# Spreading B and C by TensorE and fitting the key and output products between the state sums of a Mamba-attention-experts decoder layer

## The chip, the cores and the metric

One Trainium2 chip, eight NeuronCores. Each core handles one sequence of 128 tokens of the batch of eight, with the same program and the same weights; the cores exchange nothing. The metric is device time in microseconds of the slowest core. TensorE is called PE below, VectorE DVE, ScalarE ACT, GpSimd POOL, and SyncE, which issues all DMAs, SP.

## The reference, cut to what matters

```python
# hidden 512, inner 1024, 16 states, 32 dt ranks, sequence 128
proj = layernorm(x) @ W_in.T; xs, gate = proj[..., :1024], proj[..., 1024:]
u = silu(causal_conv4(xs))
ts, B, C = split(u @ W_x.T, 32, 16, 16); each divided by its own rms
dt = softplus(ts @ W_dt.T + b_dt)
for t in range(128):                      # state: 1024 x 16
    state = state * exp(dt[t][:, None] * A) + (dt[t] * u[t])[:, None] * B[t][None, :]
    y[t] = state @ C[t]
x = x + ((y + u * D) * silu(gate)) @ W_out.T
x = x + attention(layernorm(x), ctx)      # 32 query heads, 8 key/value heads of 128, causal
x = x + experts(layernorm(x))             # 64 experts of rank 8, top 16
```

## The kernel before

The program is written by hand for each engine, and semaphores alone order the engines against each other. The inner dimension of 1024 is cut into NC = 8 chunks of 128 partitions, the 16 states into PARTS = 4 parts of four. A step q = 4c + j treats chunk c and part j for all 128 tokens at once, as 512 columns; there are 32 steps. Up to the recurrence PE computes the projection (`in_x`), B, C and the dt ranks (`ssm_part`), the argument of softplus (`dt_part`, four units k of two chunks each) and the gate projection (`in_gate`). DVE normalises the 64 rows of dt ranks, B and C into the tile `ssm` and raises `ssm_ok`.

B and C are then rows of 128 tokens on single partitions, but every step needs them on all 128 partitions. SP writes them to DRAM (`bc_rows`) and reads them back eight times with a broadcast of 256 KB each, a part of B or of C per DMA, into `bbc` and `cbc` (L270). Softplus runs over ACT (`softplus_exp`, `softplus_ln`), DVE (`softplus_one`, `softplus_err`, `softplus_max`, `softplus_sum`) and POOL (`softplus_err` of the odd units) and ends in `dt` with `dt_ok`.

A step needs the decay exp(dt A), which ACT writes into one of four PSUM banks (`decay`, L549, four activations), and dt u B, which POOL writes into `dbu` (L376 for steps 1 to 3, then L390 for two steps at a time; DVE makes step 0 itself, L793). DVE scans over the tokens (`states`, L808) and multiplies by C (`times_c`, L821); for eight steps that multiplication is POOL's (L364). In those steps the scan writes to `ch`, not to a bank. PE adds up the four states of a step and the four parts of a chunk with the identity as stationary operand (`state_sums`, L1133 and L1140). DVE multiplies the sum by the gate (`gated`, L832), and PE multiplies by `w_out` (`out_part`, L1154). DVE adds the result to the residual (L876, here called the **end of the recurrence**), after which come layer norm, attention and experts.

Before the first state sum, PE's queue holds the keys, `project_keys(0)` and `project_keys(1)` (L1025 with `ctx_sb`): two banks of four heads, for which `w_k` arrives in three DMAs, the last two behind the broadcasts or around them on SP. ACT copies the two banks out with `keys_copy`, after the decays of steps 4 and 6.

## Time and profile before

| | us |
|---|---|
| median of 3 runs | 185.28 (184.92 to 186.42) |
| profiled execution, its own time | 187.2 |
| its span on the slowest core (core 4) | 185.1 |
| spans of the eight cores in it | 179.4 to 185.1 |
| PE busy | 163.1 |
| POOL busy | 118.3 |
| ACT busy | 109.0 |
| DVE busy | 108.4 |

The profile holds one execution, with the events of all eight cores. Each core's times count from its own first instruction. A view is of core 4, the slowest, unless another core is named. In the instruction views an entry in square brackets is the idle time of the engine just before that instruction and what ended it. PE instructions of float32 operands appear twice in the trace, so "x16" stands for eight matmuls of the program.

### The profile page before, as it was taken

Reading aid. Unit: us, or ns where it says so; the run is one execution under the profiler, and the core shown is the slowest. Engines: PE = TensorE matmul, PEld = TensorE weight load, DVE = VectorE, ACT = ScalarE, POOL = GpSimd, SP = SyncE. Lnnn points to the kernel's source line nnn. Section 1 sums busy time; section 2 is a strip of 40 time slices with the busy share of each in tenths; the row PEclk is TensorE's granted clock in tenths of the full one; section 3 lists DMA queues with packets and bytes.
Section 4 is the critical chain, followed back from the end, with each engine's and each line's share of the span. In section 5 each row is a group of like instructions: output and inputs, shape, how many; then the busy total and the mean of one; then the engine's idle time right before and its main releaser. Section 6 shows DMA issues by size and latency. Waiting matters only on the chain.

```text
span 185.1 us, 3169 instructions; the slowest of 8 cores (179.4 to 185.1 us)
## 1 busy us (share of the span) xinstructions
PE 163.1 (88%) x1123; PEld 145.1 (78%) x1123; DVE 108.4 (59%) x224; ACT 109.0 (59%) x303; POOL 118.3 (64%) x90
## 2 busy tenths in 40 slices
PE   5299999642799988799999897999999999999994
PEld 5199899542798876577774897999999898978893
DVE  1417637599969999999945034142423414274663
ACT  2515778345288669779702773967668394854230
POOL 5001317296799899998520389598879969649110
PEclk9858999978589999999999999999999999999999
DMA  3799938999999999920002591029385550000001
GB/s 75 216 338 321 333 112 126 247 230 236 342 335 350 319 347 333 421 119 7 0 0 64 189 423 71 0 44 412 117 336 207 250 227 5 0 0 0 0 4 57
DMA packets 7053, 33.37 MB, mean 180 GB/s; under 512 B 925, under 2 KB 1597, under 8 KB 4350
## 3 DMA queue, kind: packets, MB, share of 16 engines
q1 hardware_dynamic: 7038, 33.18, 54.6%
q8 instruction: 9, 0.15, 0.3%
q14 instruction: 6, 0.05, 0.1%
HBM read 32.89 MB, written 0.28 MB: 179 GB/s over the span
## 4 chain that ended last, share of the span: by engine, by line
PE 60%; DMA 13%; POOL 9%; issue 7%; SPq 4%; DVE 4%; ACT 3%; DVEq 0%; POOLq 0%; ACTq 0%
PE bank L1025 22%; DMA w_kv<-in_w_k 7%; POOL dbu L390 6%; PE bank L1017 5%; PE bank L1019 5%; PE bank L1018 5%; PE bank L1140 4%; PE bank L1183 4%; DMA w_big<-in_w_x_in 4%; PE bank L1117 3%; SPq L270 3%; PE bank L1192 2%; POOL ch L364 2%; PE bank L1154 1%; PE bank L1053 1%
## 5 line engine op out<-in xcount | busy, mean ns | idle before, releaser
L409 POOL TENSOR_TENSOR w_big_lo<-w_big,wd_hi 128x2048 fp32r<-128x2048 f32 (+1 forms) x9 | 36.8, 4094 | 15.7 <-ACT wd_hi L610 15.7
L1140 PEld LDWEIGHTS bank<-ch,ident 128*128 128x128 f32 x256 | 31.4, 196 | 8.6 <-DVE ch L821 5.2
L1140 PE MATMUL bank<-ch,ident 128*128 128x128 f32 x256 | 33.8, 283 | 2.9 <-DVE ch L821 1.9
L390 POOL TENSOR_TENSOR dbu<-dtu,bbc 128x1024 f32<-128x1024 f32 x14 | 33.1, 2368 | 2.8 <-DVE dtu L861 2.5
L1025 PEld LDWEIGHTS bank<-xt,wq_sb 128*128 128x128 f32 x256 | 29.7, 192 | 1.1 <-issue 0.6
L1025 PE MATMUL bank<-xt,wq_sb 128*128 128x128 f32 x256 | 30.1, 275 | 0.3 <-ACT xt L465 0.3
L808 DVE TENSOR_TENSOR_SCAN bank<-bank,dbu 128x512 f32<-128x512 f32 x24 | 28.9, 1223 | 2.1 <-ACT bank L549 2.0
L549 ACT ACTIVATE bank<-dt,na 128x127 f32<-128x127 f32 x68 | 21.0, 356 | 5.5 <-DVE bank L787 5.5
L549 ACT ACTIVATE bank<-bank,na 128x127 f32<-128x127 f32 x60 | 16.6, 345 | 11.8 <-DVE bank L787 11.7
L602 ACT ACTIVATE pr<-sm,nmx 128x128 f32<-128x128 f32 x32 | 12.5, 391 | 16.0 <-DVE nmx L890 16.0
L1025 PE MATMUL bank<-ctx_sb,w_kv 128*128 128x128 f32 x64 | 11.0, 347 | 8.5 <-DMA w_kv<-in_w_k 4.3
L1025 PEld LDWEIGHTS bank<-ctx_sb,w_kv 128*128 128x128 f32 x64 | 10.4, 256 | 8.9 <-DMA w_kv<-in_w_k 4.5
L821 DVE TENSOR_TENSOR ch<-bank,cbc 128x512 f32<-128x512 f32 x24 | 16.6, 694 | 0.0
L610 ACT ACTIVATE wd_hi<-w_big 128x2048 fp32r<-128x2048 f32 x8 | 15.2, 1904 | 0.0
L900 DVE TENSOR_TENSOR pt_lo<-bank,pt_hi 128x512 fp32r<-128x512 f32 (+1 forms) x9 | 5.7, 631 | 16.2 <-ACT pt_hi L622 16.2
L1017 PE MATMUL bank<-wd_hi,at_hi 128*128 128x512 f32 (+1 forms) x36 | 14.3, 398 | 0.0
L1019 PE MATMUL bank<-w_big_lo,at_hi 128*128 128x512 f32 (+1 forms) x36 | 13.3, 370 | 0.0
L1018 PE MATMUL bank<-wd_hi,at_lo 128*128 128x512 f32 (+1 forms) x36 | 13.3, 370 | 0.0
L886 DVE TENSOR_TENSOR sm<-bank,mask 128x512 f32<-128x512 f32 (+1 forms) x9 | 5.7, 632 | 12.6 <-PE bank L1183 12.6
L335 POOL TENSOR_TENSOR ud<-u,cst_sb 128x256 f32<-128x256 f32 x4 | 2.5, 615 | 16.2 <-ACT u L483 16.2
L1025 PE MATMUL bank<-xt,w_big 128*128 128x128 f32 x64 | 10.0, 335 | 2.6 <-DMA w_big<-in_w_x_in 2.6
L1025 PEld LDWEIGHTS bank<-xt,w_big 128*128 128x128 f32 x64 | 9.9, 249 | 2.9 <-DMA w_big<-in_w_x_in 2.9
(153 smaller groups left out, 311.9 us busy)
## 6 DMA issues: line engine op xcount, KB each, us to landing
w_big<-in_w_d SPq DMA_DIRECT2D x8, 1024.0 KB, 13.2
wq_sb<-in_w_q SPq DMA_DIRECT2D x8, 1024.0 KB, 15.8
w_big<-in_w_x_in SPq DMA_DIRECT2D x4, 512.0 KB, 8.5
w_big<-in_w_gate SPq DMA_DIRECT2D x4, 512.0 KB, 12.9
wo_sb<-in_w_out SPq DMA_DIRECT2D x1, 2048.0 KB, 19.3
w_kv<-in_w_v SPq DMA_DIRECT2D x1, 2048.0 KB, 29.5
w_kv<-in_w_k SPq DMA_DIRECT2D x1, 1024.0 KB, 16.5
w_kv<-in_w_k SPq DMA_DIRECT2D x2, 512.0 KB, 10.1
```

Of the source, the lines that this page charges most:

```text
L390: nc.gpsimd.tensor_tensor(dbu[:, i % DBU_SLOTS, :].rearrange("p (n t) -> p n t", n=2 * PART), dtu[:, c, None, :].broadcast_to([P, 2 * PART ...
L409: nc.gpsimd.tensor_tensor(wd_lo[:, s, heads], wd_sb[:, s, heads], wd_hi[:, g % WD_HI_SLOTS, heads].bitcast(F32), ALU.subtract).then_inc(wd ...
L549: last = act(bank[q % 4][:, SEQ * n + 1:SEQ * (n + 1)], source, ACT.Exp, scale=na[:, c, PART * j + n:PART * j + n + 1])
L602: last = act(pr[:, g % 2, j, :], sm[:, g % 2, j, :], ACT.Exp, bias=nmx[:, g % 2, j:j + 1], accum_out=psum_row[:, g % 2, j:j + 1])
L610: act(wd_hi[:, g % WD_HI_SLOTS], wd_sb[:, g % WD_SLOTS], ACT.Copy).then_inc(wd_hi_ok, 1)
L808: nc.vector.tensor_tensor_scan(to, bank[q % 4], dbu[:, q // 2 % DBU_SLOTS, COLS * (q % 2):COLS * (q % 2 + 1)], 0.0, ALU.mult, ALU.add).the ...
L821: nc.vector.tensor_tensor(ch[:, q % CH_SLOTS, :], bank[q % 4], cbc[:, PART * j:PART * (j + 1), :].rearrange("p n t -> p (n t)"), ALU.mult) ...
L1017: mm(to, w_hi, m_hi, start=first, stop=False)
L1018: mm(to, w_lo, m_hi, start=False, stop=False)
L1019: return mm(to, w_hi, m_lo, start=False, stop=last)
L1025: ins = mm(to, w(k), m(k), start=k == 0, stop=k == KT - 1)
L1140: ins = mm(to, ident[:, :], ch[:, q % CH_SLOTS, SEQ * n:SEQ * (n + 1)], start=False, stop=q % PARTS == PARTS - 1 and n == PART - 1)
```

## The change

Parts 0 and 1 of B and part 0 of C no longer go through DRAM. `spread_rows` on PE multiplies `ssm` by a column of the identity that is broadcast to 128 columns, which copies one row to all partitions: four matmuls for each part, twelve in all, into banks 6, 4 and 5. `rows_copy` on ACT copies the banks to `bbc` and `cbc`. DVE reads B's part 0 for step 0 directly from its bank and computes dt u of chunk 0 itself. The other five parts are still broadcast by DMA, in the order B2, C1, B3, C2, C3.

On ACT softplus of unit 0 stands ahead of the sigmoid of gate unit 0, which moves behind the decays of steps 4 to 6. On DVE the softplus work of units 2 and 3 moves behind the first and second scan, and sums 1 to 3 behind scans 3, 5 and 6. All of `softplus_err(3)` moves from POOL to DVE, and `silu_gates(0)` on POOL moves from ahead of the recurrence into it. The keys become four pairs of heads in one bank (`key_pair`); they stand between the state sums, after step 1 and after chunks 0, 1 and 2, and `w_k` arrives in four DMAs. The first products with `w_out` stand later (`OUT_AFTER`), for which `y` has four slots in place of two.

On DVE around the first scan (bank0 to bank3 are the decays, `bank1,wq_sb` is `softplus_max` of unit 1, `conv<-bank` the copy of gate columns), before:

```order
L747 TENSOR_SCALAR conv<-bank7 128x256
L793 TENSOR_TENSOR dbu<-dtu,bbc 128x512
L768 SCALAR_TENSOR_TENSOR wq_sb<-bank2,wq_sb 128x256
L808 SCALAR_TENSOR_TENSOR bank0<-bank0,dbu 128x512
L787 MEMSET bank2 128x4
L768 SCALAR_TENSOR_TENSOR wq_sb<-bank3,wq_sb 128x256
L775 TENSOR_TENSOR dt<-dt,wq_sb 128x256
L787 MEMSET bank3 128x4
L808 SCALAR_TENSOR_TENSOR bank1<-bank1,dbu 128x512
L747 TENSOR_SCALAR conv<-bank5 128x512
L821 TENSOR_TENSOR ch<-bank0,cbc 128x512
```

and now, from the sum of unit 0 on:

```order
L821 TENSOR_TENSOR dtu<-dt,u 128x128
L824 TENSOR_TENSOR dbu<-dtu,bank6 128x512
L797 SCALAR_TENSOR_TENSOR wq_sb<-bank1,wq_sb 128x256
L816 MEMSET bank1 128x4
L840 SCALAR_TENSOR_TENSOR bank0<-bank0,dbu 128x512
L783 TENSOR_SCALAR wq_sb<-wq_sb 128x256
L788 SCALAR_TENSOR_TENSOR wq_sb<-wq_sb 128x256
L797 SCALAR_TENSOR_TENSOR wq_sb<-bank2,wq_sb 128x256
L816 MEMSET bank2 128x4
L840 SCALAR_TENSOR_TENSOR bank1<-bank1,dbu 128x512
L783 TENSOR_SCALAR wq_sb<-wq_sb 128x256
L788 SCALAR_TENSOR_TENSOR wq_sb<-wq_sb 128x256
```

Step 0 takes B from bank 6, and the work on units 2 and 3, which stood ahead of the first scan, has moved behind it.

On PE from the softplus arguments to the sums of chunk 1, before:

```order
L1069 MATMUL bank3<-ssm,wdt_sb 128x128 x2
L1053 MATMUL bank7<-xt,w_big 128x128 x4
L1053 MATMUL bank5<-xt,w_big 128x128 x16
L1025 MATMUL bank7<-ctx_sb,w_kv 128x128 x16
L1025 MATMUL bank5<-ctx_sb,w_kv 128x128 x16
L1133 MATMUL bank6<-ud,ident 128x128
L1140 MATMUL bank6<-ch,ident 128x128 x16
```

and now:

```order
L1107 MATMUL bank3<-ssm,wdt_sb 128x128 x2
L1137 MATMUL bank6<-ssm,ident 128x128 x4
L1137 MATMUL bank4<-ssm,ident 128x128 x4
L1137 MATMUL bank5<-ssm,ident 128x128 x4
L1091 MATMUL bank7<-xt,w_big 128x128 x4
L1091 MATMUL bank5<-xt,w_big 128x128 x16
L1190 MATMUL bank6<-ud,ident 128x128
L1197 MATMUL bank6<-ch,ident 128x128 x8
L1063 MATMUL bank7<-ctx_sb,w_kv 128x128 x8
L1197 MATMUL bank6<-ch,ident 128x128 x8
L1063 MATMUL bank7<-ctx_sb,w_kv 128x128 x8
```

The keys no longer stand ahead of the sums, and twelve matmuls stand ahead of the gate chunks.

On PE in chunk 4 (bank 6 takes its sum), before:

```order
L1140 MATMUL bank6<-ch,ident 128x128 x12
L1154 MATMUL bank7<-wo_sb,y 128x512
L1140 MATMUL bank6<-ch,ident 128x128 x4
```

and now:

```order
L1197 MATMUL bank6<-ch,ident 128x128 x4
L1213 MATMUL bank7<-wo_sb,y 128x512
L1197 MATMUL bank6<-ch,ident 128x128 x8
L1213 MATMUL bank7<-wo_sb,y 128x512
L1197 MATMUL bank6<-ch,ident 128x128 x4
L1174 MATMUL bank4<-w_kv,ctx_sb 128x512
```

Chunk 4 has one output product more, and the first product for the values.

```diff
--- before.py
+++ after.py
...
+KEY_PAIRS = G // 2
+Y_SLOTS = 4
+OUT_AFTER = (12, 16, 18, 20, 22, 26)
+VALUES_AFTER = (19, 23, 24, 27)
+B_ROWS, C_ROWS = 0, 1
+SPREAD = ((B_ROWS, 0), (B_ROWS, 1), (C_ROWS, 0))
+LOADED = ((B_ROWS, 2), (C_ROWS, 1), (B_ROWS, 3), (C_ROWS, 2), (C_ROWS, 3))
...
-            y = sb("y", [P, 2, SEQ], sc)
+            y = sb("y", [P, Y_SLOTS, SEQ], sc)
+        rows_full, rows_ok, dtu0_ok = sem("rows_full"), sem("rows_ok"), sem("dtu0_ok")
...
-        k_bank, v_bank = [bank[7], bank[5]], [bank[4], bank[5]]
+        rows_bank = [bank[6], bank[4], bank[5]]
+        k_bank, v_bank = bank[7], [bank[4], bank[5]]
...
-            eng.dma_start(wk_sb[:, 0:G // 2], w_k[0]).then_inc(wk_in[0], 16)
+            eng.dma_start(wk_sb[:, 0:2], w_k[0, :, 0:2]).then_inc(wk_in[0], 16)
...
-            eng.dma_start(wk_sb[:, G // 2:3 * G // 4], w_k[1, :, 0:G // 4]).then_inc(wk_in[1], 16)
+            eng.dma_start(wk_sb[:, 2:4], w_k[0, :, 2:4]).then_inc(wk_in[1], 16)
...
-            for is_c, j in ((0, 0), (0, 1), (0, 2), (1, 0), (0, 3), (1, 1), (1, 2), (1, 3)):
+            for is_c, j in LOADED:
...
-            eng.dma_start(wk_sb[:, 3 * G // 4:G], w_k[1, :, G // 4:]).then_inc(wk_in[2], 16)
+            for p in (2, 3):
+                eng.dma_start(wk_sb[:, 2 * p:2 * (p + 1)], w_k[1, :, 2 * p - 4:2 * p - 2]).then_inc(wk_in[p], 16)
...
             def dt_times_u(k):
-                cols = slice(UNIT * k, UNIT * (k + 1))
+                cols = slice(max(UNIT * k, 1), UNIT * (k + 1))
...
-                eng.wait_ge(c_in[j], 16)
+                if j:
+                    eng.wait_ge(c_in[j], 16)
...
-            silu_gates(0)
...
-            softplus_err(3)
-            eng.wait_ge(dtu_ok, 1)
+            eng.wait_ge(dtu0_ok, 1)
             for q in range(1, PARTS):
-                eng.wait_ge(b_in[q], 16)
+                if q == 1:
+                    eng.wait_ge(rows_ok, 1)
+                else:
+                    eng.wait_ge(b_in[q], 16)
...
-            eng.wait_ge(b_in[0], 16)
+            eng.wait_ge(rows_ok, len(SPREAD))
...
+                if i == 4:
+                    silu_gates(0)
...
             def dt_to_psum(k):
...
+                if k == 0:
+                    eng.wait_ge(rows_ok, len(SPREAD))
...
-                elif j == 0 or q == 1:
+                elif j == 0:
...
-                source = dt[:, c, 1:] if q == 0 or q >= STEPS // 2 else dt_bank[:, SEQ * (c % 4) + 1:SEQ * (c % 4 + 1)]
+                source = dt[:, c, 1:] if q < PARTS or q >= STEPS // 2 else dt_bank[:, SEQ * (c % 4) + 1:SEQ * (c % 4 + 1)]
...
             def keys_copy(k):
-                eng.wait_ge(k_full, k + 1)
-                act(kt_sb[:, G // 2 * k:G // 2 * (k + 1), :].rearrange("p g t -> p (g t)"), k_bank[k],
+                eng.wait_ge(k_full, 2 * (k + 1))
+                act(kt_sb[:, G // 2 * k:G // 2 * (k + 1), :].rearrange("p g t -> p (g t)"), k_bank,
...
+            def rows_copy(i):
+                eng.wait_ge(rows_full, i + 1)
+                is_c, j = SPREAD[i]
+                act((cbc if is_c else bbc)[:, PART * j:PART * (j + 1), :].rearrange("p n t -> p (n t)"), rows_bank[i],
+                    ACT.Copy).then_inc(rows_ok, 1)
...
-            for stage in range(3):
-                sigmoid(0, stage)
...
-            softplus_exp(3)
...
+            rows_copy(1)
+            decay(1)
+            softplus_exp(3)
+            rows_copy(2)
+            decay(2)
+            softplus_ln(1)
+            decay(3)
+            rows_copy(0)
...
-            decay(1)
-            softplus_ln(1)
-            softplus_ln(2)
-            softplus_ln(3)
-            for q in range(2, STEPS):
+            for q in range(PARTS, STEPS):
...
+                if q < PARTS + 3:
+                    sigmoid(0, q - PARTS)
...
-                if q == 2:
+                if q == 4:
+                    softplus_ln(2)
+                    softplus_ln(3)
+                if q == 6:
...
-                if q == 4:
-                    keys_copy(0)
-                if q == 6:
-                    keys_copy(1)
+                if q in (8, 16):
+                    keys_copy(q // 8 - 1)
...
             def dbu_first():
...
-                eng.wait_ge(dtu_ok, 1)
-                eng.wait_ge(b_in[0], 16)
+                eng.wait_ge(dt_ok, 1)
+                nc.vector.tensor_tensor(dtu[:, 0, :], dt[:, 0, :], u[:, 0, :], ALU.mult).then_inc(dtu0_ok, 1)
+                eng.wait_ge(dtu0_ok, 1)
+                eng.wait_ge(rows_full, 1)
...
-                                        dtu[:, 0, None, :].broadcast_to([P, PART, SEQ]), bbc[:, 0:PART, :],
+                                        dtu[:, 0, None, :].broadcast_to([P, PART, SEQ]),
+                                        rows_bank[0].rearrange("p (n t) -> p n t", n=PART),
...
             def states(q):
...
-                if q < PARTS:
+                if q == 0:
+                    eng.wait_ge(rows_ok, 2)
+                elif q < PARTS:
...
-                if c >= 2:
-                    eng.wait_ge(y_free, c - 1)
-                nc.vector.tensor_tensor(y[:, c % 2, :], y_bank[c % 2][:, 0:SEQ], sg[:, c, :], ALU.mult).then_inc(y_ok, 1)
+                if c >= Y_SLOTS:
+                    eng.wait_ge(y_free, c - Y_SLOTS + 1)
+                nc.vector.tensor_tensor(y[:, c % Y_SLOTS, :], y_bank[c % 2][:, 0:SEQ], sg[:, c, :], ALU.mult).then_inc(y_ok, 1)
...
+            zero_first(0)
...
-            softplus_one(2)
-            zero_first(0)
-            softplus_err(2)
+            dbu_first()
...
-            softplus_one(3)
...
-            gates(1)
-            dbu_first()
-            softplus_max(2)
             for q in range(STEPS):
...
+                    softplus_one(2)
+                    softplus_err(2)
+                    softplus_max(2)
...
+                if q == 1:
+                    softplus_one(3)
+                    softplus_err(3)
...
+                    zero_first(3)
+                if q == 2:
+                    gates(1)
+                if q == 3:
+                    gates(2)
...
-                    zero_first(3)
-                if q == 1:
-                    gates(2)
-                if q in (2, 3):
-                    softplus_sum(q)
+                if q in (5, 6):
+                    softplus_sum(q - 3)
...
+                    eng.wait_ge(dt_ok, 2)
...
+            def spread_rows(i):
+                is_c, j = SPREAD[i]
+                if i == 2:
+                    eng.wait_ge(graw_ok, 1)
+                for n in range(PART):
+                    row = RDT + NS * is_c + PART * j + n
+                    ins = mm(rows_bank[i][:, SEQ * n:SEQ * (n + 1)], ident[0:SSM, row:row + 1].broadcast_to([SSM, P]),
+                             ssm[0:SSM, :], start=True, stop=True)
+                ins.then_inc(rows_full, 1)
             for k in range(UNITS):
...
-            for c in range(3, NC):
+            for i in range(len(SPREAD)):
+                spread_rows(i)
+            in_gate(3)
+            eng.wait_ge(rows_ok, 2)
+            for c in range(4, NC):
...
-            def project_keys(k):
-                if k == 0:
+            def key_pair(p):
+                if p == 0:
...
-                eng.wait_ge(graw_ok, k + 2)
-                for t in range(G // 2):
-                    if k == 0 or t % 2 == 0:
-                        eng.wait_ge(wk_in[k + (k and t // 2)], 16)
-                    ins = over_k(k_bank[k][:, SEQ * t:SEQ * (t + 1)], lambda q: wk_sb[:, G // 2 * k + t, q, :],
+                    eng.wait_ge(graw_ok, 2)
+                elif p == 2:
+                    eng.wait_ge(k_ok, 1)
+                eng.wait_ge(wk_in[p], 16)
+                for t in range(2):
+                    at = 2 * (p % 2) + t
+                    ins = over_k(k_bank[:, SEQ * at:SEQ * (at + 1)], lambda q: wk_sb[:, 2 * p + t, q, :],
...
-                    eng.wait_ge(ssm_ok, 1)
+                    eng.wait_ge(rows_ok, len(SPREAD))
...
-                    eng.wait_ge(k_ok, 2)
+                    eng.wait_ge(graw_ok, 3)
...
-                    if 0 < c < NC - 1 and q % PARTS == PARTS - 2:
-                        out_part(c - 1)
-                    if NC // 2 < c < NC - 1 and q % PARTS in (0, PARTS - 1):
-                        project_values(0, 2 * (c - NC // 2 - 1) + q % PARTS // (PARTS - 1))
+                    if q in OUT_AFTER:
+                        out_part(OUT_AFTER.index(q))
+                    if q in VALUES_AFTER:
+                        project_values(0, VALUES_AFTER.index(q))
+                    if q == 1:
+                        key_pair(0)
...
             def out_part(c):
...
-                    eng.wait_ge(k_ok, 1)
+                    eng.wait_ge(k_ok, 2)
...
-                ins = mm(o_bank, y[:, c % 2, :], wo_sb[:, c, :], start=c == 0, stop=c == NC - 1)
+                ins = mm(o_bank, y[:, c % Y_SLOTS, :], wo_sb[:, c, :], start=c == 0, stop=c == NC - 1)
...
-            for k in range(2):
-                project_keys(k)
             for c in range(NC):
...
+                if c < KEY_PAIRS - 1:
+                    key_pair(c + 1)
```

## Rows read from the trace of the kernel before

**Rows 1.** Cores: span and mean granted TensorE clock

```profile
core 4: 185.1 us, clock 0.954
core 5: 179.4 us, clock 1.000
```

**Rows 2.** Timeline of DVE, core 4: start us, us, operation

```profile
24.75 0.27 DVE L753 TENSOR_TENSOR ssm<-bank,rms_r 64x128 f32<-64x128 f32 x1
...
34.44 0.69 DVE L793 TENSOR_TENSOR dbu<-dtu,bbc 128x512 f32<-128x512 f32 x1 [3.00 <-DMA bbc<-bc_rows]
...
35.38 1.22 DVE L808 TENSOR_TENSOR_SCAN bank<-bank,dbu 128x512 f32<-128x512 f32 x1
36.53 0.42 DVE L768 SCALAR_TENSOR_TENSOR wq_sb<-bank,wq_sb 128x256 f32<-128x256 f32 x1
...
52.72 1.23 DVE L808 TENSOR_TENSOR_SCAN bank<-bank,dbu 128x512 f32<-128x512 f32 x1 [1.98 <-ACT bank L549]
...
54.47 1.21 DVE L808 TENSOR_TENSOR_SCAN ch<-bank,dbu 128x512 f32<-128x512 f32 x1
...
97.73 0.69 DVE L876 TENSOR_TENSOR xres<-xres,bank 128x512 f32<-128x512 f32 x1 [1.43 <-PE bank L1154]
```

**Rows 3.** The chain that ended last, core 4: start us, us, what

```profile
33.62 13.60 DMA w_kv<-in_w_k
```

**Rows 4.** Timeline of PE, core 4

```profile
25.17 2.02 PE L1069 MATMUL bank<-ssm,wdt_sb 65*128 65x128 f32 x16
...
31.54 3.81 PE L1025 MATMUL bank<-ctx_sb,w_kv 128*128 128x128 f32 x32
...
47.27 3.78 PE L1025 MATMUL bank<-ctx_sb,w_kv 128*128 128x128 f32 x16 [4.34 <-DMA w_kv<-in_w_k]
```

**Rows 5.** Timeline of DVE, core 5

```profile
24.38 0.27 DVE L753 TENSOR_TENSOR ssm<-bank,rms_r 64x128 f32<-64x128 f32 x1
26.56 0.29 DVE L757 TENSOR_SCALAR wq_sb<-wq_sb 128x256 f32<-128x256 f32 x1 [1.91 <-ACT wq_sb L506]
...
27.95 0.61 DVE L775 TENSOR_TENSOR dt<-dt,wq_sb 128x256 f32<-128x256 f32 x1
...
32.19 1.22 DVE L808 TENSOR_TENSOR_SCAN bank<-bank,dbu 128x512 f32<-128x512 f32 x1
...
37.45 1.56 DVE L775 TENSOR_TENSOR dt<-dt,wq_sb 128x256 f32<-128x256 f32 x1
...
48.77 1.22 DVE L808 TENSOR_TENSOR_SCAN ch<-bank,dbu 128x512 f32<-128x512 f32 x1
...
62.12 1.22 DVE L808 TENSOR_TENSOR_SCAN ch<-bank,dbu 128x512 f32<-128x512 f32 x1
...
91.96 0.69 DVE L876 TENSOR_TENSOR xres<-xres,bank 128x512 f32<-128x512 f32 x1 [1.43 <-PE bank L1154]
```

**Rows 6.** Timeline of ACT, core 5

```profile
25.72 0.37 ACT L504 ACTIVATE wq_sb<-bank 128x256 f32<-128x256 f32 x1
...
29.48 1.24 ACT L549 ACTIVATE bank<-dt,na 128x127 f32<-128x127 f32 x4 [0.48 <-DVE bank L787]
```

**Rows 7.** Timeline of POOL, core 5

```profile
32.48 3.95 POOL L376 TENSOR_TENSOR dbu<-dtu,bbc 128x512 f32<-128x512 f32 x3
36.39 4.84 POOL L390 TENSOR_TENSOR dbu<-dtu,bbc 128x1024 f32<-128x1024 f32 x2
43.74 2.35 POOL L390 TENSOR_TENSOR dbu<-dtu,bbc 128x1024 f32<-128x1024 f32 x1 [2.51 <-DVE dtu L861]
```

**Rows 8.** Timeline of POOL, core 4

```profile
36.17 3.89 POOL L376 TENSOR_TENSOR dbu<-dtu,bbc 128x512 f32<-128x512 f32 x3 [3.62 <-DMA bbc<-bc_rows]
```

**Rows 9.** Timeline of PE, core 5, the last chunk

```profile
86.37 3.83 PE L1140 MATMUL bank<-ch,ident 128*128 128x128 f32 x32
90.04 1.88 PE L1154 MATMUL bank<-wo_sb,y 128*128 128x512 f32 x4
```

**Rows 10.** Windows, core 4: stretch, length, busy us of PE, PEld, DVE, ACT, POOL, granted clock, DMA share, GB/s

```profile
46.00:51.00 5.00, 3.73 (x17) 3.73 (x18) 4.74 (x8) 1.46 (x6) 3.64 (x3) 0.50 0.99 333
```

More of the change, by code:

```diff
@@ L172, in bass_decoder @@
         win_in, gate_in = sems("win_in", WIN_DMAS), sems("gate_in", WIN_DMAS)
-        wk_in, wv_in = sems("wk_in", 3), sem("wv_in")
+        wk_in, wv_in = sems("wk_in", KEY_PAIRS), sem("wv_in")
         wq_in, wd_in = sems("wq_in", WQ_SLOTS), sems("wd_in", WD_SLOTS)
@@ L765, in softplus_max @@
             def softplus_max(k):
-                eng.wait_ge(err_odd if k % 2 else err_even, k // 2 + 1)
+                if k == 1:
+                    eng.wait_ge(err_odd, 1)
+                else:
+                    eng.wait_ge(err_even, max(k, 1))
                 nc.vector.scalar_tensor_tensor(out=sp[:, k, :], in0=z_bank[k], scalar=0.0, in1=sp[:, k, :],
```

## Prediction

> **What bounds the kernel now.** I first read the spans of the eight cores [rows 1]: they do the same work, yet core 5 ends 5.7 us before core 4, which sets the time. So the question is what core 5 is spared. The timelines of DVE on both cores [rows 2, 5] answer it when each is counted from the moment at which B and C are ready, the end of L753: 25.02 us on core 4 and 24.65 us on core 5. All times with a plus sign below count from there.
>
> | | core 4 | core 5 |
> |---|---|---|
> | first scan | +10.36 | +7.54 |
> | scan 8 (the second that writes `ch`) | +29.45 | +24.12 |
> | end of the recurrence, L876 | +72.71 | +67.31 |
> | from L876 to the end of the span | 87.4 | 87.4 |
>
> From scan 8 to L876 core 4 takes 43.26 us and core 5 43.19, and behind L876 both take 87.4. The difference lies wholly between +0 and scan 8, in three places. The first broadcast of B lands at 34.44, and DVE has waited 3.00 us for it [rows 2]. The last part of `w_k` is issued at 33.62 and takes 13.60 us [rows 3]; PE stands 4.34 us before it, with all state sums behind it in its queue [rows 4], ACT's `keys_copy` waits for PE, and DVE waits 1.98 us for the decay behind that copy [rows 2]. The rest is sums on DVE.
>
> On core 5 none of this costs much, and DVE has no idle row there from the first scan to scan 8. From there a chunk takes (62.12 - 48.77) / 2 = 6.67 us [rows 5]. A scan occupies 1.15 us to the next start (36.53 - 35.38, [rows 2]), four of them 4.6, so about 0.6 us are left for each of the three products and less for the rest. **DVE bounds the recurrence**, and a wait that the change removes is worth something only until DVE is busy throughout. Core 5 is thus nearly the floor, and the slowest core can fall to about that level.
>
> **The change up to the first scan.** Softplus of unit 0 stood behind the sigmoid and began at 25.72, +1.07 [rows 6]. Its argument is ready earlier: PE begins 0.15 us behind +0 and spends 2.02 / 4 = 0.5 us on a unit [rows 4], with the way to ACT about +0.85. That gives 0.2 to 0.25 us: the sum of unit 0, which ended at 27.95 + 0.61 = +3.91 [rows 5], ends at about +3.65. Then DVE makes dt u of one chunk (0.3 to 0.5, between the 0.29 and 0.61 of rows 5), `dbu` from the bank (0.69), and `softplus_max(1)` (0.33 to 0.42). The first scan starts at **+5.4**. What it needs is there: the rows of B0 after 2.02 + 8 x 0.126 us on PE, +3.2; `decay(0)` takes 1.24 [rows 6] from +3.7.
>
> The twelve spreading matmuls cost PE 24 x 0.126 = 3.0 us and wait ahead of the gate chunks, which end at +11.9 in place of 31.54, +6.5. The last gate copy stands on DVE behind scan 3, after +14, so 2 us of cover remain. The three copies on ACT I take at 0.6 us, less than the 1.24 of four smaller activations [rows 6]; they lie between decays that would otherwise be early. On POOL `softplus_err(3)` goes, which it did while waiting.
>
> **From the first scan to scan 8.** Between scans 0 and 1 now stand three softplus operations, 0.29 + 0.42 + 0.33, and I add 0.4 for waits on POOL (next paragraph): scan 1 at +8.0. Three more and one product: +10.65. Scan 2 needs B2, which is now the first broadcast, in the place in which B0 was; that landed at 34.44 on core 4, +9.4, and POOL then needs a third of 3.95 us [rows 7]: +10.7, so nothing is lost. Scan 3 could start at +12.9. It needs B3, the third broadcast; the second came 36.17 - 34.44 = 1.73 us behind the first [rows 2, 8], so B3 lands at +12.9, and scan 3 starts at +12.9 (DVE) to +14.1 (DMA on core 4). I take +13.6. The late part of the transfer thus costs at most 1.2 us. Gate copy, sum 1, product: scan 4 at +17.2. From there to scan 8: four scans 4.6, three products 1.8, dt u 0.35, two sums 0.6 plus their waits 0.7. **Scan 8 at +25.2.**
>
> The waits on POOL are the uncertain term. A sum of dt reads two tiles of SBUF. In rows 5 it begins at 37.45 and takes 1.56 us, though a sum that meets nothing takes about 0.34; POOL's first L390 started at 36.39 [rows 7] and half of 4.84 later, at 38.81, it ended; the sum ended 0.2 us behind it. So DVE stood until POOL was through. Sums 1 to 3 now all stand where POOL works without pause, and so may `softplus_err` of units 2 and 3. If none waits, scan 8 comes at +23.3; if each of the five waits half of a 2.4 us operation, 6.0 us in place of the 2.3 in my sum, at +28.9. I take 2.3 between them, nearer to the lower end: on core 5 before, the sum of unit 0 (0.61) and the one of 1.56 us waited 0.3 and 1.2 us [rows 5].
>
> The Trainium skill, in "SBUF — State Buffer", section "Who interferes with whom", says that a VectorE instruction with two SBUF inputs contends with a GpSimd instruction that reads SBUF, and that the port pair is held exclusively. By that rule each of the five waits out whatever POOL has begun, which is the third rival below; the row of 1.56 us agrees with it.
>
> **Keys and output products.** Key pairs cost PE 3.81 / 2 = 1.9 us each at full clock [rows 4], as before, but in gaps: the first after step 1, the others between chunks, where PE has 6.67 us for 3.83 us of sums [rows 9]. `w_k` now has to be there at about +27 for the third pair, where the last part before came at 47.22, +22.2, behind three more broadcasts. The wait of DVE for ACT goes, and nothing takes its place: `keys_copy(1)` stands behind `decay(16)`, two steps ahead of its scan. Chunk 4 now has two output products and one for the values, 3 x 0.94 [rows 9] = 2.8 us and 3.83 + 0.2 for sums, 6.8 with overlaps of some 0.4 counted twice, against 6.67 on DVE. It fits, and the last chunk is as before, so scan 8 to L876 stays 43.2. POOL has 0.7 us more (`silu_gates(0)`), but starts its L390 series earlier and waits for DVE, not DVE for it.
>
> **The sum.** Span of the slowest core: 25.0 + 25.2 + 43.2 + 87.4 = **180.8 us**, 4.3 less than 185.1. An execution like the profiled one (187.2, so 2.1 around its span) would take 182.9. The median of the runs shown is 1.9 below the profiled one. If that is the cost of profiling, the median falls by the whole 4.3, to 181.0; if the slowest core had only fewer of the waits in those runs, they have 1.9 of the gain already, and it falls to 182.9. I take the middle, **181.9 us**. A core like core 5 should gain nothing and may lose 1 us.
>
> **Rivals.** (a) *More gain*: the vector work never meets POOL's, scan 8 at +23.3, 1.9 less: 180.0. For it: core 5 is idle nowhere and yet pays those waits now. Against it: the sums moved into POOL's busiest stretch. 0.16.
> (b) *The broadcasts stay late.* If the spacing behind `w_k` is 3.5 us and not 1.73, B3 lands at +16.4, scan 3 starts at +17.7, 4.1 us later than I take it: 186.0, no change within 1%. For it: core 4 waited 3.00 us for the first broadcast. Against: three transfers fewer, half a megabyte of `w_k` less ahead of them. 0.08.
> (c) *DVE stands behind POOL at every sum*: +28.9, 185.6, no change. It also happens that the early start is then used up by it. 0.08.
> (d) *Slower: PE falls to half its clock and stays there in chunk 4.* At 46 to 51 us core 4 was granted 0.50 of its clock, 1.2 of 2.4 GHz, behind the wait for `w_k` [rows 10], and 16 key matmuls took 3.78 us in place of 1.9 [rows 4]. Now PE idles a while before the copies at +8 and between sums. Chunk 4 has 6.6 us of PE work; at half clock 13.2, against 6.67 on DVE, so one chunk at half clock puts the sums 6.5 us behind, and the end with them: 188.4. It decides from about half a chunk on, since chunks 5 and 6 are as full and give nothing back. Against it: before, the clock was back to 1.000 on core 5 and the new waits are shorter than 4.3 us. 0.05.
>
> On (d) the Trainium skill, in "TensorE: Matmul & The Clock Gate", section "HAM oscillation", describes a kernel whose waits between bursts put the array back to 1.2 GHz each time. Rows 10 agree for one long wait; by the rule alone, if the sums' short gaps counted too, (d) would be the result.
>
> **Chances.** Forecast 0.60, (a) 0.16, (b) 0.08, (c) 0.08, (d) 0.05, something unseen 0.03. A measurement of this kernel can tell about 1% from no change, 183.4 us. The forecast and (a) lie below it, and the milder forms of (b) and (c) too: faster 0.79, same 0.15, slower 0.06. The range from 179.8 to 184.2 takes in (a), the forecast with both readings of the median, and (b) and (c) at a third of their price; it leaves out about 0.18.
>
> **What the profile after would show.** First scan at +5.4, scan 3 at +13 to +14, scan 8 near +25 on all eight cores, and 43.2 and 87.4 us behind that; spans of the cores within 2.5 us of each other, with core 5 no faster; no wait of DVE for ACT; no wait of PE for `w_k`. Granted clock below 1.0 from chunk 4 on would speak for (d), a wait of `dbu` for B3 beyond +14 for (b), sums of over 1.5 us for (c). I would be wrong above all if DVE's own order left it idle between scans, for which nothing in the trace before has a price.

## The result and the profile after

| | before | changed |
|---|---|---|
| median of 21 executions each, us | 185.96 (184.92 to 187.88) | 185.18 (184.03 to 203.51) |
| ratio, 95% interval | | 0.9951 (0.9927 to 0.9975) |
| profiled execution, its own time, us | 187.2 | 184.9 |
| spans of the eight cores in it, us | 179.4 to 185.1 | 178.4 to 183.1 |

In some executions of every kernel, before and changed, one die is granted a lower clock and the time is longer, up to 204 us; eight of the 21 changed ones are such, and every ratio and every figure below from timed executions leaves them out (the median of the other 13 is 184.80). The kernel became 0.5% faster, where 1.8% was forecast: no change by the bound of 1%, and above the range whichever median is taken.

The spans of the cores:

```profile
core 2: 183.1 us, clock 0.961
...
core 6: 178.4 us, clock 0.981
```

They answer to [rows 1]. The timeline of DVE on core 2, now the slowest (start us, us, operation, in brackets the idle time ahead and its releaser), answers to [rows 2, 5]:

```profile
24.76 0.27 DVE L779 TENSOR_TENSOR ssm<-bank,rms_r 64x128 f32<-64x128 f32 x1
...
30.65 1.23 DVE L840 TENSOR_TENSOR_SCAN bank<-bank,dbu 128x512 f32<-128x512 f32 x1
...
33.58 1.23 DVE L840 TENSOR_TENSOR_SCAN bank<-bank,dbu 128x512 f32<-128x512 f32 x1 [0.38 <-issue]
...
37.65 1.23 DVE L840 TENSOR_TENSOR_SCAN bank<-bank,dbu 128x512 f32<-128x512 f32 x1 [0.92 <-POOL dbu L388]
...
39.76 1.22 DVE L840 TENSOR_TENSOR_SCAN bank<-bank,dbu 128x512 f32<-128x512 f32 x1
40.89 0.67 DVE L773 TENSOR_SCALAR conv<-bank 128x512 f32<-128x512 f32 x1
41.48 2.32 DVE L804 TENSOR_TENSOR dt<-dt,wq_sb 128x256 f32<-128x256 f32 x1
43.73 0.72 DVE L855 TENSOR_TENSOR ch<-bank,cbc 128x512 f32<-128x512 f32 x1
...
44.38 1.20 DVE L840 TENSOR_TENSOR_SCAN ch<-bank,dbu 128x512 f32<-128x512 f32 x1
...
47.60 1.07 DVE L804 TENSOR_TENSOR dt<-dt,wq_sb 128x256 f32<-128x256 f32 x1
...
52.40 1.21 DVE L840 TENSOR_TENSOR_SCAN ch<-bank,dbu 128x512 f32<-128x512 f32 x1
...
95.58 0.69 DVE L914 TENSOR_TENSOR xres<-xres,bank 128x512 f32<-128x512 f32 x1 [1.43 <-PE bank L1213]
```

Counted from the end of L779 (25.03), as in the prediction: first scan +5.6, scan 8 +27.4, end of the recurrence (now L914) +70.55, and 87.5 us from there to the end of the span. No row from scan 3 to scan 8 shows idle time, yet the sum at 41.48 takes 2.32 us, where one that meets nothing takes about 0.4. POOL on the same core shows why [rows 7, 8]:

```profile
36.28 2.62 POOL L388 TENSOR_TENSOR dbu<-dtu,bbc 128x512 f32<-128x512 f32 x2 [4.28 <-DMA bbc<-bc_rows]
38.86 4.66 POOL L402 TENSOR_TENSOR dbu<-dtu,bbc 128x1024 f32<-128x1024 f32 x2
```

The second of the two products runs from 38.86 + 2.33 = 41.19 to 43.52; the sum began at 41.48 and ended at 43.80. It stood through a whole product of POOL, and **such a wait shows as a long duration, not as idle time.** The product with C at 43.73, which reads one tile from PSUM, takes its usual 0.72 beside POOL.

All eight cores are alike now. From +0, mean over the cores and its spread:

| | before | changed |
|---|---|---|
| first scan | 9.2 (7.5 to 10.4) | 5.6 (all) |
| scan 3 to scan 4 | 2.5 | 4.7 |
| scan 8 | 26.7 (24.1 to 29.4) | 27.5 (26.4 to 28.4) |
| end of the recurrence | 70.0 (67.3 to 72.7) | 70.65 (69.6 to 71.5) |

The worst cores gain, the good ones lose, and the mean core is 0.65 us slower. Since a core's +0 itself lies between 20.7 and 25.0 us in this execution, any of them can be the slowest. I take it from this, without a run for it, that the metric follows the mean core nearly as much as the worst stage.

### The profile page after: what moved, and what is told of

Same layout as the page of the kernel before. It is cut to its first block, busy times and chain, and to the rows that moved or that the text cites. A ratio compares the mean times of both kernels' runs of the same rounds, so it can differ in the third digit from the quotient of the medians.

```text
span 183.1 us, 3211 instructions; the slowest of 8 cores (178.4 to 183.1 us)
## 1 busy us (share of the span) xinstructions
PE 164.7 (90%) x1147; PEld 147.0 (80%) x1147; DVE 109.5 (60%) x226; ACT 110.9 (61%) x306; POOL 116.8 (64%) x88
## 4 chain that ended last, share of the span: by engine, by line
PE 65%; POOL 13%; DMA 10%; issue 5%; DVE 3%; ACT 2%; SPq 1%; DVEq 0%
PE bank L1063 20%; PE bank L1197 8%; POOL dbu L402 7%; DMA bbc<-bc_rows 5%; PE bank L1055 5%; PE bank L1057 5%; PE bank L1056 5%; PE bank L1242 4%; DMA w_big<-in_w_x_in 4%; PE bank L1174 4%; PE bank L1213 3%; POOL ch L376 3%; PE bank L1251 2%; PE bank L1091 1%; DVE dt L804 1%
## 5 line engine op out<-in xcount | busy, mean ns | idle before, releaser
L402 POOL TENSOR_TENSOR dbu<-dtu,bbc 128x1024 f32<-128x1024 f32 x14 | 33.1, 2373 | 2.5 <-issue 2.5
L840 DVE TENSOR_TENSOR_SCAN bank<-bank,dbu 128x512 f32<-128x512 f32 x24 | 28.9, 1218 | 1.4 <-POOL dbu L388 0.9
L565 ACT ACTIVATE bank<-dt,na 128x127 f32<-128x127 f32 x80 | 24.7, 356 | 6.3 <-DVE bank L816 5.6
L565 ACT ACTIVATE bank<-bank,na 128x127 f32<-128x127 f32 x48 | 13.3, 346 | 7.3 <-DVE bank L816 7.2
L448 POOL TENSOR_TENSOR pr<-pr,rcp 128x512 f32<-128x512 f32 (+1 forms) x9 | 8.5, 950 | 5.1 <-DVE rcp L933 5.1
L376 POOL TENSOR_TENSOR ch<-ch,cbc 128x512 f32<-128x512 f32 x8 | 10.5, 1309 | 1.4 <-DVE ch L840 1.4
```

The costliest lines, as they stand in the source:

```text
L376: nc.gpsimd.tensor_tensor(states_of, states_of, cbc[:, PART * j:PART * (j + 1), :].rearrange("p n t -> p (n t)"), ALU.mult).then_inc(chp_f ...
L402: nc.gpsimd.tensor_tensor(dbu[:, i % DBU_SLOTS, :].rearrange("p (n t) -> p n t", n=2 * PART), dtu[:, c, None, :].broadcast_to([P, 2 * PART ...
L565: last = act(bank[q % 4][:, SEQ * n + 1:SEQ * (n + 1)], source, ACT.Exp, scale=na[:, c, PART * j + n:PART * j + n + 1])
L840: nc.vector.tensor_tensor_scan(to, bank[q % 4], dbu[:, q // 2 % DBU_SLOTS, COLS * (q % 2):COLS * (q % 2 + 1)], 0.0, ALU.mult, ALU.add).the ...
```

## The experiments

Theory A: what the early start gave is lost again because VectorE's softplus operations with two SBUF inputs, moved behind the scans, meet GpSimd's products and stand until those end. Rival B: the late part 2 of B sets scan 2 and with it all that follows. Rival C: the keys and output products between the sums, or the spreading matmuls, cost what is missing. Ratios are to the kernel before in the same series; "mean core" is the mean span of the eight cores over the timed executions.

| kernel | ratio (95%) | mean core, us | slowest core, us | scan 8, mean | end of recurrence, mean (spread) |
|---|---|---|---|---|---|
| before (first series / second) | | 180.1 / 180.3 | 182.5 / 182.4 | | |
| keys_only | 0.993 (0.989 to 0.997) | 178.6 | 181.0 | +25.9 | +69.1 (67.5 to 70.9) |
| spread_only | 0.994 (0.989 to 1.000) | 180.0 | 182.0 | +26.9 | +70.1 (69.7 to 70.6) |
| sum1_early | 0.992 (0.988 to 0.995) | 178.9 | 181.0 | +25.3 | +68.5 (67.9 to 69.1) |
| wk1_late | 0.996 (0.992 to 1.001) | 180.6 | 182.2 | +27.3 | +70.5 (70.2 to 70.6) |
| after_again | 1.003 (0.999 to 1.007) | 181.0 | 182.9 | +27.4 | +70.6 (69.6 to 71.2) |
| sums_early | one execution, 182.36 us | 178.9 | 180.6 | +25.3 | +69.1 (67.7 to 71.7) |
| sums_wk_late | 0.988 (0.985 to 0.992) | 178.8 | 180.4 | +24.6 | +68.4 (68.0 to 68.7) |
| softplus_ahead | 0.994 (0.990 to 0.998) | 179.0 | 181.8 | +25.3 | +68.5 (67.7 to 69.7) |
| clear_of_products | 0.983 (0.976 to 0.991) | 177.7 | 180.5 | +24.8 | +67.9 (66.8 to 69.0) |
| clear_wk_late | 0.983 (0.977 to 0.989) | 178.0 | 180.3 | +24.6 | +67.8 (66.8 to 68.2) |
| softplus_all_ahead | none | 178.8 | 180.8 | +23.3 | +67.1 (67.0 to 67.5) |
| all_ahead_wk_late | none | 178.7 | 181.0 | +23.3 | +67.0 (66.9 to 67.4) |

**One half of the change at a time.** keys_only is the kernel before with the key pairs and the output products between the sums and all else as it was; spread_only is the changed kernel with the keys ahead of the sums and the output products in their old places:

```diff
+            for k in range(2):
+                project_keys(k)
             for c in range(NC):
                 state_sums(c)
-                if c < KEY_PAIRS - 1:
-                    key_pair(c + 1)
```

> The kernel before with only the keys in pairs and the output products fitted between the state sums; B and C all by DMA, and the order of DVE and POOL as before. Theory A (the change gives back on DVE, between scan 0 and scan 8, what it gains ahead of it): the wait of DVE for the decay behind keys_copy (2.0 us on core 4) goes and nothing comes for it, so scan 8 starts at +24 to +27.5 after B and C are ready, by core, with the first scan at +7.5 to +10.4 as before, and the slowest core gains 2 us on before: ratio to before 0.988 to 0.993, as fast as the full change or faster. Rival B (the key fitting is worth little, the early first scan is the whole gain): ratio 0.997 to 1.003.

> The changed kernel with the keys and output products put back ahead of the state sums and in their old places (two key banks, copies after the decays of steps 4 and 6, w_k in three DMAs). Theory A: the first scan stays at +5.6 and scan 4 at +19.4, but the wait for the last part of w_k can come back; it now stands behind five broadcasts and not eight, so scan 8 at +27.4 to +29, ratio to before 0.995 to 1.005. Rival B (spreading carries the gain): scan 8 at +27.4 on all cores and ratio 0.993 to 0.997, as the full change.

In keys_only the stretch from scan 4 to scan 8 falls to 6.7 us on all cores, from 7.6 in the mean, and the end by 0.9; the first broadcast still arrives late, as here on core 7 (DVE), and the cores differ as before:

```profile
33.54 0.69 DVE L796 TENSOR_TENSOR dbu<-dtu,bbc 128x512 f32<-128x512 f32 x1 [3.03 <-DMA bbc<-bc_rows]
```

Fitting the keys is thus a gain by itself, and the half that takes it back is the other one: spread_only waits for `w_k` for 0.57 us at most (core 4), and ends at +70.1, where keys_only ends at +69.1. Of the 2.2 us that are missing at scan 8, the keys between the sums account for 0.6 by these traces (+27.5 and +26.9); by the mean cores, each beside the kernel before, for 0.8. Rival C falls with that as the main cause, and the spreading matmuls took their 2.94 us for a forecast 3.0 (PE, core 2 of the changed kernel; it answers to [rows 4]):

```profile
27.14 2.94 PE L1137 MATMUL bank<-ssm,ident 64*128 64x128 f32 x24
...
33.23 3.84 PE L1091 MATMUL bank<-xt,w_big 128*128 128x128 f32 x32 [2.07 <-ACT cbc L577]
...
48.47 3.62 PE L1063 MATMUL bank<-ctx_sb,w_kv 128*128 128x128 f32 x16
```

**The sum of unit 1 behind scan 1, and w_k behind the broadcasts.** sum1_early moves one call; wk1_late moves the second DMA of `w_k` behind the five broadcasts:

```diff
                 if q == 1:
+                    softplus_sum(1)
...
                 if q == 3:
                     gates(2)
-                    softplus_sum(1)
```

> The changed kernel with the sum of softplus unit 1 on DVE moved from behind scan 3 to behind scan 1, where POOL waits for B2. Theory A (the sum stood 2.0 us because POOL was in an L402 operation): the sum takes 0.4 to 0.6 us there, scan 4 comes 4.7 - 1.9 = 2.8 us after scan 3, scan 8 starts at +25.4 to +26.0 in place of +27.4, ratio to the changed kernel 0.990, to before 0.984 to 0.988. Rival B (the sum waits for something else, such as the logarithm or dt of ACT): the time moves with it, scan 3 comes later by 2 us, no gain.

> The changed kernel with the second 512 KB of w_k issued behind the five broadcasts and not ahead of them. Theory C (B2 is late because w_k stands ahead of it in the queues): B2 lands 1.5 to 3 us earlier, on all cores by +9, scan 2 at +11.8 to +12.6 on all, scan 8 0 to 0.9 us earlier: ratio to the changed kernel 0.996 to 1.0. Rival (the broadcasts are slow by themselves or by the round trip through DRAM): B2 lands at +11 as now. Theory A holds that either way less than 1 us comes of it, since an early B2 makes POOL's first operations meet softplus_err on DVE.

DVE in sum1_early, core 2:

```profile
37.20 0.42 DVE L804 TENSOR_TENSOR dt<-dt,wq_sb 128x256 f32<-128x256 f32 x1
...
40.25 1.22 DVE L840 TENSOR_TENSOR_SCAN bank<-bank,dbu 128x512 f32<-128x512 f32 x1
...
42.62 1.21 DVE L840 TENSOR_TENSOR_SCAN ch<-bank,dbu 128x512 f32<-128x512 f32 x1
```

and POOL there, idle when the sum runs:

```profile
39.10 4.68 POOL L402 TENSOR_TENSOR dbu<-dtu,bbc 128x1024 f32<-128x1024 f32 x2 [3.07 <-ACT bbc L577]
```

The same sum takes 0.42 in place of 2.32, scan 3 to 4 takes 2.4 us on all cores, and the end comes 2.1 us earlier. That is theory A for one meeting. wk1_late brings scan 2 to between +12.2 and +12.6 on all cores, from 11.8 to 13.5, and the mean ends 0.16 us earlier: an earlier part 2 of B by itself does not bring the gain, and rival B falls as the main cause. Why an earlier part 2 gives so little, core 4 of the changed kernel shows, where it lands early. DVE:

```profile
30.66 1.37 DVE L788 SCALAR_TENSOR_TENSOR wq_sb<-wq_sb 128x256 f32<-128x256 f32 x1
```

and POOL, whose second product starts at 29.21 + 3.95 / 3 = 30.53:

```profile
29.21 3.95 POOL L388 TENSOR_TENSOR dbu<-dtu,bbc 128x512 f32<-128x512 f32 x3 [0.94 <-ACT bbc L577]
```

`softplus_err(2)` takes 1.37 us in place of 0.42: the product that comes earlier is met by the error.

**The changed kernel again, all sums early, and the softplus order of before.** sums_early puts the sums of units 1 to 3 behind scan 1 and their logarithms on ACT ahead of the decay of step 2, sums_wk_late adds the later `w_k`, softplus_ahead puts the work on units 2 and 3 back ahead of the first scan, all but the error and the maximum of unit 3:

```diff
             softplus_sum(0)
+            softplus_one(2)
+            softplus_err(2)
+            softplus_max(1)
+            softplus_one(3)
+            zero_first(1)
             dbu_first()
-            softplus_max(1)
-            zero_first(1)
+            softplus_max(2)
             for q in range(STEPS):
                 states(q)
                 if q == 0:
-                    softplus_one(2)
-                    softplus_err(2)
-                    softplus_max(2)
                     zero_first(2)
-                if q == 1:
-                    softplus_one(3)
                     softplus_err(3)
                     softplus_max(3)
```

> The changed kernel itself, beside the kernel before and the other three, so that the mean span over the eight cores can be compared on one chip. Theory A (what a core lost at the sum of unit 1 took back what the early start gave): the mean span over the cores is at or above that of the kernel before, by 0.3 to 1 us, and the slowest core stands about 1.5 us above the mean, against 2.4 us for the kernel before. Rival (the changed kernel has shorter cores and only its slowest is unlucky): mean span at least 1 us below that of the kernel before.

> The changed kernel with softplus_ln of units 1 to 3 ahead of decay(2) on ScalarE and the sums of units 1 to 3 on VectorE behind scan 1, where it waits for part 2 of B anyway. Theory A: no sum then stands behind a product of GpSimd, and three sums (0.34, 1.07 and 0.40 us, and 2.32 for that of unit 1) leave the stretch behind scan 2. Scan 2 at about +12.7 as before, scan 3 to 4 at 2.4 us, scan 4 to 8 at 6.6 us in place of 8.0, scan 8 at +23.9, end of the recurrence at +67.1 (3.5 us less than the changed kernel), mean span 3.5 us lower, ratio to the kernel before about 0.985. Rival B (GpSimd's products, which then start earlier against VectorE's, or the decays, become the bound): scan 8 stays at +25 and the end at +68.5, as when the sum of unit 1 alone was moved.

> As the kernel before this one (sums of units 1 to 3 behind scan 1), and the second half megabyte of w_k behind the five broadcasts. Theory: part 2 of B lands about 1 us earlier, so GpSimd's product for step 2 starts at about +10; if the sums do not meet it, scan 2 comes at +11.8 and scan 8 at +23.0; if they meet it (the sum behind scan 1 then takes over 1 us), scan 2 stays at +12.7 and scan 8 at +23.9 and nothing is gained over the earlier kernel. I lean to the second, since moving w_k alone moved scan 2 by only 0.3 us.

> The changed kernel with the softplus work of units 2 and 3 on VectorE back ahead of the first scan (all but the error of unit 3 and its maximum, which stand behind scan 0), its sums where the change put them. If the move behind the scans is what made the first scan early and is worth its price: first scan +7.0, scan 2 at +12.6 as before because part 2 of B sets it, scan 8 at +27.4, end of the recurrence +70.6, no difference. So the early first scan alone is worth nothing. Rival: each 1 us at the first scan reaches the end, scan 8 at +28.8 and the end at +72.0.

after_again has a mean core of 181.0 us beside 180.3 of the kernel before: the mean core is slower by 0.7, as the 0.65 of the traces says. Its ratio of 1.003 beside the 0.995 of the first measurement also says that the change as it stands is no gain that can be relied on. In sums_early the stretch from scan 4 to 8 falls to 6.7 as expected, but scan 2 comes at +14.1 in the mean and not +12.7 (in sums_wk_late at +13.4): the three sums now stand ahead of it. They take 1.09 us where they meet nothing, 2.59 on core 6 and 5.15 on core 3, where they meet POOL, and on four cores the error of unit 2 or 3 takes 1.37 to 1.42 us beside them. Core 3 alone, with scan 2 at +16.7, raises the mean by 0.4. Both expectations for softplus_ahead missed, and this taught the most. Its first scan is 1.2 us later and its scan 2 is 1.6 earlier. DVE on core 5:

```profile
29.52 1.22 DVE L840 TENSOR_TENSOR_SCAN bank<-bank,dbu 128x512 f32<-128x512 f32 x1
...
33.38 1.22 DVE L840 TENSOR_TENSOR_SCAN bank<-bank,dbu 128x512 f32<-128x512 f32 x1
...
37.20 1.86 DVE L804 TENSOR_TENSOR dt<-dt,wq_sb 128x256 f32<-128x256 f32 x1
```

Part 2 of B does not explain it alone: on cores 0, 1 and 3 of the changed kernel POOL's product for step 2 starts at +9.4 to +9.8 and scan 2 at +12.6 to +13.5; on cores 1, 2 and 3 of softplus_ahead it starts at +9.8 to +10.0 and scan 2 at +11.1 to +11.3. What the change placed behind the scans stood in the way of scan 2, by its own time and by what it met. The sum of unit 1 still meets L402 there (1.86 us on core 5).

**Both moves, and then all softplus work ahead.** clear_of_products combines the last two: as softplus_ahead, with the sums of units 1 and 2 and their logarithms moved to around scan 0; clear_wk_late adds the later `w_k` to it, and all_ahead_wk_late to the next one. In softplus_all_ahead every sum stands ahead of dt u of chunk 0, for which POOL's products wait, so that none can be met; the copy of bank 6 on ACT now waits until `dbu` of step 0 is made:

```diff
             softplus_sum(0)
-            dbu_first()
+            softplus_one(2)
+            softplus_err(2)
+            softplus_one(3)
             softplus_max(1)
             zero_first(1)
...
+            softplus_sum(1)
...
+            softplus_sum(2)
+            softplus_sum(3)
+            dbu_first()
...
             for q in range(STEPS):
                 states(q)
```

> Both moves at once in the changed kernel: the softplus work of units 2 and 3 back ahead of the first scan, and softplus_ln and the sums of units 1 and 2 around scan 0, where GpSimd waits for part 2 of B; the sum of unit 3 stays behind scan 6. Theory A (the two meetings of VectorE's two-input SBUF operations with GpSimd's products cost 2.1 and 2.0 us per core, one by one, and add up): first scan +6.8, scan 2 at +11.0 to +11.9, scan 3 to 4 at 2.4 us, scan 4 to 8 at 7.0 us, scan 8 at +23.6 in the mean, end of the recurrence +66.9, mean span over the cores 177.5 us against 181.0 of the changed kernel, ratio to the kernel before about 0.982. Rival B (one bound behind both: the second move gives nothing once the first is made): the end at +68.5 as with either alone, mean span 179.0.

> As clear_of_products, and the second half megabyte of w_k behind the five broadcasts. In clear_of_products what is left of the wait before scan 2 is part 2 of B. Theory: on cores where it lands late (GpSimd's product for step 2 at +9.5 or later) it comes about 1 us earlier, scan 2 is at +11.0 to +11.4 on all cores, the end of the recurrence at +66.7 with under 0.6 us between the cores. Rival: the earlier transfer makes GpSimd's products meet the error and the sums behind scan 0, scan 2 comes at +12 or later and the mean end is above that of clear_of_products.

> The changed kernel with all softplus work, the sums of all four units too, ahead of dt u of chunk 0 on VectorE. GpSimd's products wait for that dt u, so none of this work can meet them. Theory A (waits behind GpSimd's products were what the softplus operations cost behind the scans): the first scan is late, at +8.3, yet no softplus operation takes over 0.6 us; scan 2 at +11.2 on cores where part 2 of B is there, scan 4 at +15.7, scan 8 at +22.6 (6.9 us behind scan 4), end of the recurrence +66.0 on those cores and up to +67.5 where part 2 of B is late. Rival (the later first scan is passed on whole): scan 8 at +25 or later, the end above that of clear_of_products, whose mean is +67.9.

> As softplus_all_ahead, and the second half megabyte of w_k behind the five broadcasts. Theory A: part 2 of B is there on every core and nothing is left for it to meet, so all eight cores have scan 2 at +11.2 and the end of the recurrence at +66.0 to +66.3; mean span 176.8 us, ratio to the kernel before about 0.978. Rival (part 2 of B was late for another reason than w_k): cores differ by over 1 us at scan 2 as in softplus_all_ahead.

clear_of_products takes 181.83 us in the median, the kernel before 185.01. By the traces it gained 2.7 us per core of the 3.7 expected. Of the missing 1.0 the stretch from scan 4 to scan 8 accounts for 0.8: it takes 7.8 us for an expected 7.0, since the sum of unit 3, left behind scan 6, takes 1.15 to 1.17 us on all cores. It stands behind POOL's product with C, as here on core 3. DVE:

```profile
43.66 1.16 DVE L804 TENSOR_TENSOR dt<-dt,wq_sb 128x256 f32<-128x256 f32 x1
```

and POOL, which is through at 43.28 + 1.27 = 44.55, 0.27 us ahead of the sum's end:

```profile
43.28 1.27 POOL L376 TENSOR_TENSOR ch<-ch,cbc 128x512 f32<-128x512 f32 x1
```

The rest comes from the cores on which part 2 of B is early: there the sum of unit 2 and the error of unit 3 met POOL in their new place. DVE, core 5:

```profile
32.95 0.42 DVE L804 TENSOR_TENSOR dt<-dt,wq_sb 128x256 f32<-128x256 f32 x1
...
33.28 1.49 DVE L804 TENSOR_TENSOR dt<-dt,wq_sb 128x256 f32<-128x256 f32 x1
34.70 1.48 DVE L788 SCALAR_TENSOR_TENSOR wq_sb<-wq_sb 128x256 f32<-128x256 f32 x1
```

POOL, core 5:

```profile
33.12 2.77 POOL L388 TENSOR_TENSOR dbu<-dtu,bbc 128x512 f32<-128x512 f32 x2 [0.90 <-DMA bbc<-bc_rows]
```

Its product for step 2 starts at +8.1 there. On cores 2, 3 and 7 it starts at +9.2 to +10.4, neither that sum nor that error takes over 0.42 us, and they end at +66.8 to +67.4, about as expected. An earlier transfer makes a core slower here, as the rival in the expectation of clear_wk_late had it, which gained nothing (+67.8). softplus_all_ahead takes the meetings away for good. DVE, core 1:

```profile
32.26 0.28 DVE L822 TENSOR_TENSOR dtu<-dt,u 128x128 f32<-128x128 f32 x1
...
33.37 2.35 DVE L841 TENSOR_TENSOR_SCAN bank<-bank,dbu 128x512 f32<-128x512 f32 x2
...
36.21 1.22 DVE L841 TENSOR_TENSOR_SCAN bank<-bank,dbu 128x512 f32<-128x512 f32 x1
...
71.88 0.29 DVE L867 TENSOR_TENSOR y<-bank,sg 128x128 f32<-128x128 f32 x1 [0.44 <-PE bank L1196]
```

POOL, core 1:

```profile
32.62 3.92 POOL L388 TENSOR_TENSOR dbu<-dtu,bbc 128x512 f32<-128x512 f32 x3 [3.65 <-DVE dtu L822]
```

The first scan is at +9.2, as late as in the mean of the kernel before (and 0.9 us later than expected), and still scan 8 is at +23.2 to +23.7 and the end at +67.1, the earliest of all and 3.5 us ahead of the changed kernel. Moving `w_k` changes nothing then. The last 1.1 us to the expected +66.0 are the later start and, from scan 8 on, 43.8 us in place of 43.2: at 71.88 DVE waits for PE's state sums in mid-recurrence, which it does on no core of the changed kernel. DVE is still busy for nearly all of it, but **PE now shows beside it, and costs 0.6 us.** sums_early and sums_wk_late have the same 43.8.

This last series has no ratio, for want of executions of the kernel before (185.81 us in one, beside medians of 182.71 and 182.77). Two things bear on the time. Behind the recurrence cores 4 to 7 take 88.3 to 90.5 us in softplus_all_ahead and 88.4 to 90.0 in all_ahead_wk_late, where every trace of the earlier series has 87.3 to 87.6, and core 5 of softplus_all_ahead was granted 0.81 of its clock from 120 to 130 us, core 0 all of it; the kernel before has longer spans on cores 4 to 7 in this series too (its mean over them has a median of 183.1 us, that over cores 0 to 3 one of 180.4), so the new order does not explain it. And on cores 0 to 3 alone, over all executions, the mean span is 177.5 us for softplus_all_ahead, 177.8 for all_ahead_wk_late and 180.25 for the kernel before. So softplus_all_ahead gains about 2.7 us on the kernel before, and clear_of_products, in its own series and over the eight cores, 2.3 (177.7 and 180.0). Which of the two is faster is open. clear_of_products is the version whose ratio shows it faster than the kernel before; that it beats the changed kernel too follows from the ratios of both to that kernel, and was not measured side by side.

## Why the prediction was wrong

It forecast 181.9 us, and 184.80 was measured. What bounds the kernel was right; the two steps that failed are scan 2, which was put at +10.7 and came at +12.6, and the waits behind POOL, put at 2.3 us in all, of which one sum alone took 1.98. Step by step:

- **What bounds the kernel.** DVE bounds the recurrence, scan 8 to L914 takes 43.15 us and the rest 87.5 on core 2, as forecast (43.2 and 87.4). The early first scan came (+5.6 for +5.4), and DVE's wait for ACT was gone. The spans lie within 5 us and not the forecast 2.5, since +0 differs by up to 4.4 us between cores, which I had not counted.
- **Scan 1** at +8.5 for +8.0: the three softplus operations each depend on the one before and start 0.4 us apart, and 0.38 us of issue follow.
- **Scan 2** at +12.6 for +10.7, the first step that failed. On core 2 it was part 2 of B: POOL's product for it starts at 36.28, +11.25, where I took the arrival of B0 before, +9.4. On cores on which it came earlier it was DVE's own work between scans 1 and 2, with an error that met POOL; with most of it moved ahead scan 2 came at +11.1 (softplus_ahead). Even where it meets nothing that work takes 3.07 us from scan to scan (core 4) and not the 2.65 of my sum. Part 3 came together with part 2, so the 0.7 us that I had put ahead of scan 3 for it fell away.
- **The waits behind POOL**, the second. I gave 2.3 us to five of them (and with that my +23.3 for none should have been 25.2 - 2.3 = +22.9). The sum of unit 1 alone waited 2.32 - 0.34 = 1.98, that of unit 2 0.73; with dt u (0.69 for 0.3) it is 3.1 on core 2 and 4.1 on core 4, where the error of unit 2 adds 0.95. I had seen in [rows 5, 7] that a sum waits until POOL is through, and rival (c) priced half a product for each; the place of the sum of unit 1, just behind the start of a 2.33 us product, makes it nearly a whole one. Scan 3 to 4 took 4.6 us for 3.6. From scan 4 to 8 the sum was right (8.0).
- These make +27.4 in place of +25.2 for scan 8: 25.0 + 27.4 + 43.2 + 87.5 = 183.1, the span. That is rival (c) in mechanism (+28.9), at three fifths of its size. sum1_early, with scan 8 at +25.3 in the mean, has 181.0 us for the slowest core, close to my sum of 180.8.
- **From the span to the median.** I took the middle of two readings of why the profiled execution stood 1.9 us above the median. Over the 13 executions the slowest core is at 182.95 us and 1.8 lie around it; for the kernel before it is 182.5 and 2.1 in the first series. So the 185.1 of the profiled execution looks like a slow draw of its worst core and not like a cost of profiling (the same 2.1 lie around it, and three of the 21 executions took longer than 187.2 us). The reading by which those runs had part of the gain already fits this, and would have given 182.9. The other 1.9 us come from the 2.2 missed at scan 8.
- **Rival (d).** The clock did fall, on five of the eight cores and ahead of 55 us only, most on core 2: 0.59 from 45 to 50 us, behind waits of 1.66 and 0.94 us in the sums. The key pair at 48.47 took 3.62 us there, where the one ahead of it took 1.95, under cover of DVE. In chunk 4 the clock was whole on all cores. The windows (stretch, length, busy us of PE, PEld, DVE, ACT, POOL, granted clock, DMA share, GB/s), beside [rows 10]:

```profile
45.00:50.00 5.00, 4.07 (x22) 3.88 (x22) 5.00 (x9) 3.30 (x13) 3.97 (x3) 0.59 0.96 311
...
65.00:70.00 5.00, 4.09 (x30) 3.36 (x28) 5.00 (x12) 3.96 (x13) 5.00 (x4) 1.00 1.01 336
70.00:75.00 5.00, 4.57 (x29) 3.61 (x30) 5.00 (x9) 4.40 (x15) 5.00 (x4) 1.00 1.01 338
```

The Trainium skill, "SBUF — State Buffer", section "Who interferes with whom", says of the shared port pair that whoever issues first has it "for the whole instruction". The rows agree to 0.3 us, 43.52 and 43.80. The Trainium skill, "TensorE: Matmul & The Clock Gate", section "HAM oscillation", has waits between bursts put the array back to 1.2 GHz. The trace of core 2 shows such a fall at 45 to 50 us (0.59, so 1.2 GHz for most of it) and none in chunk 4, where the longest gap between sums, 1.34 us ahead of 70.43, left the clock at 2.4 GHz.

## What to carry to other kernels

An operation's price is that of the place it is moved to: for VectorE work with two SBUF inputs ask what GpSimd is doing there, and put it where GpSimd waits for VectorE's own result. An earlier first step is worth nothing if the work taken out of its way stands ahead of the third: here a first scan 3.6 us later gave an end 3.5 us earlier. Before costing "the slowest core", look at how far the start of the stage differs between cores and executions; if that spread is as large as the gain of the worst core, forecast from the mean core.
